# An audio tower on one core: one ScalarE table set for exp and ln, 135 expert tiles, and the first norm's statistics on ScalarE

### Which function is being tuned?

```python
h = _L0_tok_ref(x, W_embed, b_embed, W_proj, b_proj)          # (64, 128, 256)
h = h + _L0_attn_ref(_layernorm(h), W_in, conv_w, ...)        # selective scan over 128 steps, 512 channels x 16 states
h = h + _L0_ffn_ref(_layernorm(h), w_gate, wi, wg, wo)        # 8 experts, top 2 of them per token

def _layernorm(x, axis=-1, eps=1e-05):
    m = jnp.mean(x, axis=axis, keepdims=True)
    v = jnp.var(x, axis=axis, keepdims=True)
    return (x - m) / jnp.sqrt(v + eps)

# in _L0_attn_ref
    xc = silu(conv(x_inner) + conv_b)
    delta = jax.nn.softplus(delta_raw * w_dt + b_dt)
    h = dA_t * h + dBx_t                                      # dA = exp(delta * A), dBx = delta * B * xc
    y = einsum('bdn,bn->bd', h, c_t)
    y = (y + xc * D_param) * jax.nn.silu(z)
    return y @ W_out
```

### Which lines change?

Three parts. First, ScalarE's function table is loaded by hand: one set that has both exp and ln, at the start and again after each silu. Second, the number of expert tiles is 135, the least that always holds two choices of 8192 tokens in lists of 8 experts, each rounded up to 128 rows; the loops end with a round of three tiles. Third, the first norm's statistics leave VectorE: the evacuation of the embedding, now one pass per sequence, also sums each row; ScalarE makes the negative mean, and a pass that squares the centred rows, written into xn, sums the squares. GpSimd's arithmetic after it has one operation less. Two of a group's four relu passes of the softplus move from the end of a step into scans 6 and 7 of the next one, and a third from k = 29 to k = 31.

```diff
-    NT = -(-(2 * TOKENS // P + E - 1) // 4) * 4
+    NT = (2 * TOKENS - E) // P + E
...
+            def load_exp_and_ln():
+                actq.preload_act_table_set("natural_log_exp_and_others")
+
+            load_exp_and_ln()
...
-                dst = hnew[:, 2 * m:2 * m + 2, :].rearrange("p b c -> p (b c)")
-                nc.scalar.activation(dst, bank_a, ACT.Copy).then_inc(emb_free, 1)
+                for b in (2 * m, 2 * m + 1):
+                    last = nc.scalar.activation(hnew[:, b, :], bank_a[:, (b % 2) * C:(b % 2 + 1) * C], ACT.Identity,
+                                                accum_out=total[:, b:b + 1])
+                last.then_inc(emb_free, 1)
+
+            def centre(g):
+
+                actq.wait_ge(emb_free, 2 * g + 2)
+                ahead(actq, pow1, g)
+                nc.scalar.activation(negm[:, 0, :], total[:, :], ACT.Copy, scale=-1.0 / C).then_inc(centred, 1)
+
+            def square(g, part):
+
+                if part == 0:
+                    actq.wait_ge(centred, g + 1)
+                    ahead(actq, xnt_full, NK * g)
+                    ahead(actq, sum_done, HU * (g - 2) + nth_sum[26] + 1)
+                    ahead(actq, l_full, g - 2)
+                for b in (2 * part, 2 * part + 1):
+                    last = nc.scalar.activation(xn[:, b, :], hnew[:, b, :], ACT.Square, bias=negm[:, 0, b:b + 1],
+                                                accum_out=squares[:, b:b + 1])
+                if part == 1:
+                    last.then_inc(stat1, 1)
...
             def silu_x(g, par):
                 actq.wait_ge(conv_done, NCH * (g + 1))
                 nc.scalar.activation(xc[par], xc[par], ACT.Silu).then_inc(xc_ready, 1)
+                load_exp_and_ln()
...
             def silu_z(g):
                 actq.wait_ge(z_free, NCH * (g + 1))
                 nc.scalar.activation(z[:, :, :], z[:, :, :], ACT.Silu).then_inc(z_ready, 1)
+                load_exp_and_ln()
...
                     elif not last:
-                        softplus_relu(g + 1, 3)
                         exps(g + 1, 0)
...
                     if not first:
+                        if k in (6, 7):
+                            softplus_relu(g, k - 4)
...
-                        if k in (26, 29, 30):
-                            softplus_relu(g + 1, (26, 29, 30).index(k))
+                        if k in (26, 31):
+                            softplus_relu(g + 1, (26, 31).index(k))
                         if k in (29, 30, 31):
                             evac_z(g + 1, k - 29)
+                    if more:
+                        if k == 26:
+                            centre(g + 2)
+                        if k in (29, 30):
+                            square(g + 2, k - 29)
...
@@ VectorE
-            def stats1(g):
-                dve.wait_ge(emb_free, 2 * (g + 1))
-                ahead(dve, pow1, g)
-                stats(0, hnew)
...
-                    if k == 30 and more:
-                        aggregate(g + 2, 0, stat1)
...
-                    if k == 29 and more:
-                        stats1(g + 2)
```

More of the change, by code:

```diff
@@ L45, in audio_tower @@
     REG = TOKENS + P
-    NT = -(-(2 * TOKENS // P + E - 1) // 4) * 4
+    NT = (2 * TOKENS - E) // P + E
+    assert NT % 4 == 3
     MW = 2 * NK * H + NH * C
@@ L121, in audio_tower @@
         mv = sb("mv", [P, 2, GB, 2])
+        total = sb("total", [P, GB])
+        squares = sb("squares", [P, GB])
         veps = sb("veps", [P, 2, GB])
@@ L218, in audio_tower @@
         stat_step = [sem(f"stat_step{i}") for i in range(2)]
+        centred = sem("centred")
         stat1 = sem("stat1")
@@ L468, in _ @@
                 load_tile(k, k, True)
-            with sp.Fori(XB, NT, XB) as i:
+            with sp.Fori(XB, NT - 3, XB) as i:
                 for k in range(XB):
                     load_tile(i + k, k, False)
+            for k in range(3):
+                load_tile(NT - 3 + k, k, False)
             sp.wait_ge(h2_stored, 16 * G)
@@ L506, in _, with rsqrt1, rsqrt2 @@
             pool.memset(ones_bf[:, :], 1.0).then_inc(s_const, 1)
[L508 to L520, removed]
+            def rsqrt1(g):
+                pool.wait_ge(stat1, g + 1)
+                pool.tensor_scalar(veps[:, 0, :], squares[:, :], 1.0 / C, EPS, ALU.mult, ALU.add).then_inc(pow_step[0], 1)
+                pool.wait_ge(pow_step[0], 2 * g + 1)
+                pool.tensor_tensor(rstd[:, 0, :], veps[:, 0, :], half[:, :], ALU.pow).then_inc(pow_step[0], 1)
+                pool.wait_ge(pow_step[0], 2 * g + 2)
+                pool.tensor_tensor(shift[:, 0, :], negm[:, 0, :], rstd[:, 0, :], ALU.mult).then_inc(pow1, 1)
+            def rsqrt2(g):
+                pool.wait_ge(stat2, g + 1)
+                pool.tensor_scalar(veps[:, 1, :], mv[:, 1, :, 1], EPS, 1.0, ALU.add, ALU.mult).then_inc(pow_step[1], 1)
+                pool.tensor_scalar(negm[:, 1, :], mv[:, 1, :, 0], -1.0, 1.0, ALU.mult, ALU.mult).then_inc(pow_step[1], 1)
+                pool.wait_ge(pow_step[1], 3 * g + 2)
+                pool.tensor_tensor(rstd[:, 1, :], veps[:, 1, :], half[:, :], ALU.pow).then_inc(pow_step[1], 1)
+                pool.wait_ge(pow_step[1], 3 * g + 3)
+                pool.tensor_tensor(shift[:, 1, :], negm[:, 1, :], rstd[:, 1, :], ALU.mult).then_inc(pow2, 1)
             def add_delta(g, c):
@@ L591, in step @@
                     if k == 0 and not last:
-                        rsqrt(g + 1, 0, stat1, pow1)
+                        rsqrt1(g + 1)
                     if k in (3, 6, 11):
@@ L606, in step @@
                     if k == 7 and not first:
-                        rsqrt(g - 1, 1, stat2, pow2)
+                        rsqrt2(g - 1)
                     if k in (8, 9, 10, 12, 13, 14):
@@ L636, in tail @@
                 scatter(g - 1, 0, 2)
-                rsqrt(g, 1, stat2, pow2)
+                rsqrt2(g)
                 second_row(g - 1)
@@ L643, in _ @@
             pool.wait_ge(s_const, 9)
-            rsqrt(0, 0, stat1, pow1)
+            rsqrt1(0)
             steps(step, tail)
@@ L660, in _ @@
                 add_tile(k, k, k == 0)
-            with pool.Fori(XB, NT, XB) as i:
+            with pool.Fori(XB, NT - 3, XB) as i:
                 for k in range(XB):
                     add_tile(i + k, k, False)
+            for k in range(3):
+                add_tile(NT - 3 + k, k, False)
         @block.scalar
         def _(actq):
+            def load_exp_and_ln():
+                actq.preload_act_table_set("natural_log_exp_and_others")
+            load_exp_and_ln()
             actq.wait_ge(s_zero, 1)
@@ L726, in conv_silu_first @@
                 actq.sem_inc(done, 1)
+                if c == NCH - 1:
+                    load_exp_and_ln()
             def evac_ssm_first():
@@ L860, in front @@
                     evac_h(0, m)
+                centre(0)
+                square(0, 0)
+                square(0, 1)
                 actq.wait_ge(s_par, 16 * N_PAR)
@@ L877, in front @@
                 softplus_first()
+                centre(1)
+                square(1, 0)
+                square(1, 1)
             def step(g, par, first, second, more, last):
@@ L973, in tiles @@
             def tiles(i, first, last):
-                for k in range(XB):
-                    if not (last and k == XB - 1):
+                number = 3 if last else XB
+                for k in range(number):
+                    if not (last and k == number - 1):
                         evac_x(i + k + 1, (k + 1) % XB)
@@ L982, in _ @@
             tiles(0, True, False)
-            with actq.Fori(XB, NT - XB, XB) as i:
+            with actq.Fori(XB, NT - 3, XB) as i:
                 tiles(i, False, False)
-            tiles(NT - XB, False, True)
-            weigh(NT - 1, XB - 1)
+            tiles(NT - 3, False, True)
+            weigh(NT - 1, 2)
         @block.vector
@@ L1185, in front @@
                             .then_inc(s_diag, 1)
-                stats1(0)
-                aggregate(0, 0, stat1)
                 dve.wait_ge(s_aexp, 1)
@@ L1192, in front @@
                 dve.wait_ge(s_diag, N_DIAG + 1)
-                stats1(1)
-                aggregate(1, 0, stat1)
             def step(g, par, first, second, more, last):
@@ L1346, in _ @@
             tiles(0, True, False)
-            with dve.Fori(XB, NT - XB, XB) as i:
+            with dve.Fori(XB, NT - 3, XB) as i:
                 tiles(i, False, False)
-            tiles(NT - XB, False, True)
-            evac_at(NT - 1, XB - 1)
+            tiles(NT - 3, False, True)
+            evac_at(NT - 1, 2)
         @block.tensor
@@ L1671, in _ @@
             tiles(0, True, False)
-            with pe.Fori(XB, NT - XB, XB) as i:
+            with pe.Fori(XB, NT - 3, XB) as i:
                 tiles(i, False, False)
-            tiles(NT - XB, False, True)
-            turn_act(NT - 1, XB - 1)
-            down(NT - 1, XB - 1, expert(NT - 1))
+            tiles(NT - 3, False, True)
```

(2 more changed lines are left out.)

### Where does the old version spend its time?

How to read it: one execution, slowest core, us unless ns; L and a number is a source line. 1 busy time by engine, 2 the same in 40 slices (tenths; PEclk the granted TensorE clock), 3 DMA queues, 4 the chain that set the end, 5 groups by cost and what they waited for, 6 DMA issues and landing times. The chain is left out here.

```text
span 2821.6 us, 29878 instructions
## 1 busy us (share of the span) xinstructions
PE 2586.8 (92%) x7998; PEld 1300.2 (46%) x7999; DVE 1987.6 (70%) x2175; ACT 1469.5 (52%) x2737; POOL 1949.6 (69%) x961
## 2 busy tenths in 40 slices
PE   4789999999998999989999899988599999999999
PEld 2234444344443444434444344433366666666665
DVE  1689999999999999999999999999322222222222
ACT  1665767767677676775767757664122222222222
POOL 1587999999999999999999999998222222222222
PEclk9899999999999999999999999998799999999999
DMA  1321404224042241422414224032522222222221
GB/s 41 136 105 44 148 22 159 88 77 148 23 155 86 81 147 27 155 90 74 148 34 147 96 69 146 35 135 90 172 44 45 43 44 43 45 44 44 45 44 29
DMA packets 125604, 236.15 MB, mean 84 GB/s; under 512 B 46449, under 2 KB 93714, under 8 KB 109122
## 3 DMA queue, kind: packets, MB, share of 16 engines
q1 hardware_dynamic: 98342, 200.56, 20.9%
q0 software_dynamic: 26128, 34.36, 7.1%
q10 hardware_dynamic: 1036, 0.09, 0.0%
HBM read 182.22 MB, written 53.78 MB: 84 GB/s over the span
## 5 line engine op out<-in xcount | busy, mean ns | idle before, releaser
L549 POOL TENSOR_TENSOR arena<-u,arena 128x2048 f32<-128x2048 f32 x255 | 1155.3, 4531 | 105.7 <-DVE psum L1043 44.2
L1043 DVE TENSOR_TENSOR_SCAN psum<-psum,arena 128x1024 f32<-128x1024 f32 x416 | 951.7, 2288 | 80.5 <-ACT psum L813 75.9
L1469 PE MATMUL psum<-hc,ident 128*128 128x512 f32 x1664 | 845.3, 633 | 127.4 <-DVE hc L1077 126.7
L813 ACT ACTIVATE psum<-delta,a_neg 128x508 f32<-128x508 f32 x1024 | 656.7, 674 | 0.7
L654 POOL DMA_INDIRECT out_dram<-hres,tok_id x136 | 211.8, 1557 | 598.2 <-ACT hres L971 549.6
L1469 PEld LDWEIGHTS psum<-hc,ident 128*128 128x128 f32 x1664 | 303.7, 196 | 545.8 <-DVE hc L1077 286.2
L1625 PE MATMUL psum<-arena,xnt 128*128 x1088 | 515.0, 596 | 0.0
L1077 DVE TENSOR_TENSOR hc<-psum,arena 128x1024 f32<-128x1024 f32 x416 | 507.0, 1219 | 7.5
L1337 DVE COPY z<-psum 128x512 f32<-128x512 f32 x136 | 94.1, 692 | 458.5 <-PE psum L1634 458.5
L971 ACT ACTIVATE hres<-psum,tok_w 128x256 f32<-128x256 f32 x136 | 64.5, 474 | 454.4 <-PE psum L1644 447.7
L1644 PE MATMUL psum<-arena,z 128*128 x1088 | 257.1, 379 | 0.9 <-DVE z L1337 0.9
(11 more groups left out here) (187 smaller groups left out, 2677.1 us busy)
## 6 DMA issues: line engine op xcount, KB each, us to landing
arena<-ssm_rows SPq DMA_DIRECT2D x128, 1024.0 KB, 5.8
delta<-expert_rows SPq DMA_DIRECT2D x136, 129.0 KB, 2.1
h_saved_rows<-hnew SPq DMA_DIRECT2D x16, 512.0 KB
hres<-h_saved_rows SPq DMA_DIRECT2D x16, 512.0 KB
out_dram<-h SPq DMA_DIRECT2D x16, 512.0 KB, 2.9
draw<-ssm_rows SPq DMA_DIRECT2D x16, 256.0 KB, 3.3
arena<-in_L_ffn_wg_dram SPq DMA_DIRECT2D x8, 512.0 KB
arena<-in_L_ffn_wi_dram SPq DMA_DIRECT2D x8, 512.0 KB
```

The source lines that it names most:

```text
L549: pool.tensor_tensor(dBx[k % 2], rep, b_rep[:, q * QN:(q + 1) * QN, :], ALU.mult).then_inc(dbx_ready, 1)
L813: last = nc.scalar.activation(o, d, ACT.Exp, scale=a_neg[:, c, n:n + 1])
L1043: nc.vector.tensor_tensor_scan(out_, h, src, 0.0, ALU.mult, ALU.add).then_inc(scan_done, 1)
L1469: last = nc.tensor.matmul(yacc[c % 2], ident[:, :], state[:, i, :], start=False, stop=(nth_sum[k] == LAST_SUM[c] and i == 1))
```

### What were the times without the change?

| | |
|---|---|
| time, median of 3 (lowest to highest) | 2818.79 us (2817.6 to 2820.35) |
| the profiled execution's own time; its span | 2823.41 us; 2821.6 us |
| scan stage, 200 to 1900 us: TensorE / VectorE / ScalarE / GpSimd busy | 1579.0 / 1599.1 / 1150.1 / 1552.2 us of 1700 |
| expert stage, 2030 to 2800 us: TensorE / VectorE / ScalarE busy | 769.7 / 197.7 / 176.8 us of 770 |

### What did the forecast say?

Scan stage bound by TensorE, VectorE and GpSimd, each over nine tenths busy and tied by in-order queues. Fourteen groups +18 us, tile -5.8 us, opening about -1 us: +11 us, so 2829 us, range 2797 to 2843.

### What happened to the run time?

The kernel now needs 0.85% more time.

| | before | after |
|---|---|---|
| time, median | 2818.2 us (2817.4 to 2820.4, 4 runs) | 2843.4 us (2840.9 to 2846.5, 4 runs) |
| ratio, 95% interval | | 1.0085 (1.0073 to 1.0097) |
| profiled execution's span | 2821.6 us | 2839.1 us |
| VectorE / ScalarE busy | 1987.6 / 1469.5 us | 1963.3 / 1464.0 us |
| start of the first scan; from there to the first scan of the last group; from there to the end | 95.2; 1763.9; 962.4 us | 94.6; 1788.3; 956.2 us |

The kernel is slower by 21 to 27 us. VectorE has 24 us less to do, and the stretch behind the last group's start is 6.2 us shorter, but the 15 groups between take 24.4 us longer. (The two profiled executions lie closer together, 17.5 us, than the medians, 25 us: the one of before took 2823.4 us, more than its timed runs, the one of after 2840.9 us, the lowest of its runs.)

What follows compares the result with a forecast made beforehand.

Steps and rivals of the forecast that it cites:

- The wait: ScalarE before scan 31: first two squares wait for TensorE's sum of xn, exponentials stand behind them; scan 31 about 1.3 us later.
- The table loads: ScalarE, around the logarithm: saved table switches of 1.28 us each lie where VectorE did not wait.
- The tile: Expert stage: one of 136 tiles falls away, taking off 5.82 us.
- the opening: First groups' opening, before the steady scan groups: takes off about 1 us.
- 1.3 us for each group: Scan stage: scan 31 starts about 1.3 us later, nothing downstream gives it back; fourteen groups make +18 us.
- the expected gain: VectorE, end of each group: the first norm's statistics leave, saving 1.7 us, which the prediction said turns idle.
- strongest case for the other side: Sum of xn ends earlier or slack absorbs the wait: VectorE keeps 1.7 us in 14 groups, about 2789 us; faster 0.29.

### Why the forecast of a loss held, and where its size fell short

**The main cause.** The change is slower because ScalarE's squares for the first norm, which are only there for their sums, write their unused elements into the tile xn. That tile still holds the state of scan 26, so in the group that ends near 1046 us ScalarE stands 3.40 us until TensorE has summed it, and the exponentials that scan 31, the last of the group, needs stand behind the squares in the same queue. VectorE then sits idle before scan 31 for 3.28 us in the mean of groups 1 to 13 (of 16 groups of four sequences, numbered from 0), where it had no idle time. With the squares written to a tile whose state is summed three scans earlier, and nothing else of the ScalarE work altered, the kernel took 2820.0 us instead of 2843.4 us, 1.0002 times the kernel before: the whole loss goes with that wait.

The Trainium skill, "PSUM — Partial Sum Buffer", section "Engine vs sequencer instructions", calls the queues of ScalarE, VectorE and GpSimd strict FIFO. The trace agrees: in that group the exponentials started at 1044.75 us, right behind the last square, its accumulator read and a zeroing.

**The wait, forecast and found.** The prediction expected the first two squares to wait for the sum of xn, the exponentials to stand behind them, and scan 31 to start 1.3 us later. In a group at TensorE's full clock scan 31 came 9.88 us after scan 29, where it had come 8.41 us after it: 1.47 us. The two squares with their accumulator reads took 1.0 us of the queue, as assumed; most of the rest is the 0.17 us from the end of the sum to the start of the first square, which the prediction put at nothing. The mechanism held.

**The table loads.** The prediction said that the saved loads lie where VectorE does not wait. With only the table set and the 135 tiles the kernel took 2815.7 us, 2.5 to 7.9 us less than before. From 200 to 1900 us 58 loads stood where there had been 88, with 60.8 us of idle time before the scans against 60.7 us. This step held too: the two loads saved in each group are worth nothing there.

**The tile and the opening.** The expert tile that falls away was forecast at 5.8 us. The stretch from the last group's start to the end became 6.2 us shorter in the profiled pair, 4.7 us with the table set and tiles alone, and 3.0 to 6.5 us in the four other kernels with 135 tiles, so 5.8 us fits but is not pinned down. The opening was forecast to be about 1 us shorter, without a row for it; the first scan started 0.6 us earlier.

**The step that failed: 1.3 us for each group.** The forecast was a net loss of 11 us, from 18 us in fourteen groups. The groups lost 24.4 us in the profiled pair, and the time came out 25 us up, at 2843.4 us, 0.4 us above the range's upper end. In the mean of groups 1 to 13 a group takes 119.43 us where it took 117.55 us: 1.88 us more and not 1.3 us.

Most of the difference was there at TensorE's full clock, in groups of 118.95 us against 117.19 us in most groups before: 1.76 us. Of this 1.47 us is the late scan 31. Another 0.24 us lies before scan 27, whose exponentials come later because ScalarE takes the embedding out of PSUM in single sequences with accumulator reads. From the start of that evacuation to the next pass it took 0.50 us before the change (first two rows) and takes 0.74 us after it (the others); the prediction named this work but did not price it.

```profile
1018.20 0.60 ACT L688 ACTIVATE hnew<-psum 128x512 f32<-128x512 f32 x1 [1.25 <-PE psum L1383]
1018.70 0.80 ACT L769 ACTIVATE soft<-draw,bdt,wdt 128x512 f32<-128x512 f32 x1
...
1025.53 0.38 ACT L705 ACTIVATE hnew<-psum 128x256 f32<-128x256 f32 x1 [1.00 <-PE psum L1426]
...
1026.27 0.81 ACT L810 ACTIVATE soft<-draw,bdt,wdt 128x512 f32<-128x512 f32 x1
```

The remaining 0.04 us, between scans 20 and 21, comes with the table set and tiles alone too.

TensorE's clock adds less than it seems to. In the trace after the change two groups in three show the sums ahead of scan 31 at a lower granted clock; scan 31 then waits 3.5 to 3.7 us instead of 2.80 us, and such groups take 119.6 to 119.8 us. That is 0.48 us in the mean of the 13 groups. But before the change three of these groups, two of them with the clock low over the same sums, took 118.7 to 118.8 us, which is 0.36 us in the mean, so that 0.12 us a group is left. (The third of them was long between scans 22 and 28, for a reason that stays open.) Windows of the trace after the change, a slow group and one at full clock:

```profile
912.00:919.00 7.00, 6.19 (x8) 2.54 (x9) 6.97 (x10) 5.87 (x8) 6.92 (x4) 0.53 0.75 301
...
1032.00:1039.00 7.00, 5.07 (x11) 2.11 (x12) 6.96 (x10) 5.50 (x8) 6.84 (x4) 1.00 0.73 302
```

The columns are window, length, then busy us of TensorE, its weight loads, VectorE, ScalarE and GpSimd, and the granted clock behind them: 0.53 in the first, which is the 1.2 GHz level for most of it, and 1.00, 2.4 GHz, in the second. The last two are the DMA engines' busy share and GB/s.

**Where the expected gain went.** VectorE did lose 24 us of work, and no kernel measured turned it into time. With the squares in the other tile the idle time before scan 0 of the next group grows from 0.23 to 1.46 us, because the exponentials for it stand behind a z evacuation, which waits for TensorE's projection, and two squares. Most groups then take 117.55 us, 0.32 us more than with the statistics on VectorE (117.23 us). Yet in the two profiled executions the stage from the first scan to the last group took as long, 1763.2 and 1763.4 us, so it is not shown where the difference between 2820.0 us and the 2815.7 us of the table set and tiles alone lies. The prediction's strongest case for the other side, a gain of 1.7 us a group, did not arise in any run.

**One place in the order is not the only one.** Placed one scan later in ScalarE's order, still into xn, the squares no longer held up scan 31, but the kernel took 2843.9 us: now GpSimd stood about 7 us in each group in front of the norm's arithmetic, which needs the squares' sums, and its dBx product behind it came late for scan 2. With that arithmetic also moved behind the step's second product the kernel took 2820.2 us. With the arithmetic moved alone it took 2842.5 us, as the wait for xn was untouched. So the loss follows the waits in the queues and not the amount of ScalarE work, which is the same in all these kernels.

### What carries over to other kernels?

Work moved to an engine with idle time brings its waits along: before moving it, look up what its output tile still holds, when that is released, and which instruction of the critical chain stands behind it in the same queue. A pass that is run only for its accumulated sum should write its elements where nothing is pending. After mending one wait, look for the next consumer of the late result: here the same 24 us could be lost on ScalarE's queue or on GpSimd's.

### What did the runs show of the hardware?

- Reading an accumulator is an instruction of its own on ScalarE: 0.19 us each, of which about 0.1 us shows in the spacing of the passes (1044.07 to 1044.16 us). Two 256-column squares with their reads took 1.0 us of the queue, and 1.10 us from the first start to the last end, where two norm passes of that size without a read took 1.08 us.
- A table load took 1283 ns in the mean of every group of rows, and little more: in the kernel before one started at 1030.02 us, 0.01 us behind the pass ahead of it, and the exponentials began at 1031.31 us, 0.01 us behind the load. They came 1.46 us after the start of the zeroing ahead of them, and 0.10 us after it where no load stood between (1033.73 and 1033.83 us), so that a switch cost 1.36 us. The Trainium skill, "ScalarE: Activation LUTs", section "What ACT_TABLE_LOAD costs", gives the same 1283 ns for the load and about 1380 ns of drain beside it. No such drain shows in these rows, and a switch here cost about half of what that page's sum would make it.
- The lower TensorE clock came in some groups and not in others that look alike: in the slow group above TensorE had stood idle for 2.64 us until 912.81 us, and in the group at full clock for the same 2.64 us until 1032.45 us. What decides it stays open. It costs time in the other kernels too: with the squares in the other tile most groups took 117.55 us, and those with the clock low ahead of scan 31 took 118.2 to 118.4 us.
